# Attention on eight cores: another order of the slots of a head pair, the weight split behind the normalised tiles, and four unplaced tiles of first maxima

### Which function is being tuned?

```python
h = layernorm(x) * ln_scale + ln_bias
c_q, c_kv = h @ w_down_q.T, h @ w_down_kv.T
q = rope(heads(c_q @ w_up_q.T)); k = rope(heads(c_kv @ w_up_k.T)); v = heads(c_kv @ w_up_v.T)
scores = einsum('bhqd,bhkd->bhqk', q, k) / sqrt(64)
out = softmax(scores) @ v          # then @ w_out.T + x
```

### What does the change do?

In `Step`, the 32 maxima of a pair with n >= 2 stand one in each of the slots 1 to 17, then two in three slots, the last in slot 39 (before: four in five slots, 2 to 40); for n = 1 one a slot in 6 to 17, then five in six. The chunks' sums, scaling and output move: those of the pair before's second chunk from slots 11/21 to 8/18, those of the pair's own first chunk from 35/46 to 44 and slot 3 of the next pair; GpSimd's scaling goes from units 4 and 12 to 3 and 14. In the DMA queue, pair 2's q is placed before pair 1's shift. GpSimd's weight split waits for all normalised tiles, and its rows of -1 come behind it. Four of the eight steps of first maxima use unplaced tiles instead of two.

```diff
     def gpsimd(pool):
         t.constants(pool)
 
+        pool.wait_ge(norm_done, TT)
         for o in range(2):
             pool.wait_ge(w_hi, o + 1)
             pool.tensor_tensor(t.w_lo[o][:], w_raw[o], t.w_hi[o][:].bitcast(F32), ALU.subtract).then_inc(t.w_split, 1)
+        pool.wait_ge(t.w_split, 2)
+        t.minus_rows(pool)
...
-def late_slots(n):
-
-    return (LAST_SUMS_AT, LAST_OUT_AT) if n == PAIRS - 1 else (SUMS_AT, OUT_AT)
+def chunk_work(n):
+
+    if n < 0:
+        return []
+    work = [(OUT_AT[1], "out", 2 * n - 2), (SUMS_AT[0], "sums", 2 * n - 1), (OUT_AT[0], "out", 2 * n - 1)] if n else []
+    if n < PAIRS - 1:
+        return work + [(SUMS_AT[1], "sums", 2 * n)]
+    return work[:1] + [(LAST_SUMS_AT[0], "sums", 2 * n - 1), (LAST_OUT_AT[0], "out", 2 * n - 1),
+                       (LAST_SUMS_AT[1], "sums", 2 * n), (LAST_OUT_AT[1], "out", 2 * n)]
+
+
+def chunk_scaled(n, u):
+
+    if n and u == SCALE_AT[0]:
+        return 2 * n - 1
+    if u == (LAST_SCALE_AT if n == PAIRS - 1 else SCALE_AT)[1]:
+        return 2 * n
+    return None
...
         elif n == 1:
-            self.maxima = [0] * 6 + [1, 1, 1, 1, 1, 1, 1, 1, 0] * 4 + [0] * 6
+            self.maxima = [0] * 6 + [1] * 12 + [1, 1, 1, 1, 1, 0] * 4 + [0] * 6
...
         else:
-            self.maxima = [0] * 2 + [1, 1, 1, 1, 0] * 7 + [1, 1, 1, 1] + [0] * 7
+            self.maxima = [0] + [1] * 17 + [1, 1, 0] * 7 + [1] + [0] * 8
...
-        for i in range(2):
-
-            if n >= 1 - i:
-                for slot, part in zip(late_slots(n), ("normalise", "add_y")):
-                    self.vector.setdefault(slot[i] + 1, []).append((part, 2 * n - 1 + i))
+        for slot, kind, c in chunk_work(n):
+            self.vector.setdefault(slot + 1, []).append(({"sums": "normalise", "out": "add_y"}[kind], c))
...
-MOVED_FROM = 2
+MOVED_FROM = 4
...
-SUMS_AT, OUT_AT = (11, 35), (21, 46)
+SUMS_AT, OUT_AT = (8, 44), (18, 3)
...
-SCALE_AT = (4, 12)
+SCALE_AT = (3, 14)
...
-            if 0 < m < EARLY_FROM:
+            if m == 1:
                 place_shift(m - 1)
-            place_wide(m)
-            if m >= EARLY_FROM:
+            place_wide_q(m)
+            if m == 2:
+                place_shift(m - 1)
+            place_wide_k(m)
+            if m > 2:
                 place_shift(m - 1)
             place_rest(m)
...
+
+    def minus_rows(pool):
         for p in range(2):
             for h in range(2):
                 row = slice(shift_row[h], shift_row[h] + 1)
...
-                    for i in range(2):
-                        if n >= 1 - i and u == (LAST_SCALE_AT if n == PAIRS - 1 else SCALE_AT)[i]:
-                            scale(2 * n - 1 + i)
+                    if chunk_scaled(n, u) is not None:
+                        scale(chunk_scaled(n, u))
```

More of the change, by code:

```diff
@@ L390 @@
 AHEAD = 3
-EARLY_FROM = 3
 def which_maximum(r):
@@ L488, in swap, with place_wide_q @@
                     sp.dma_start(swapped[o][i:P:2, :], rot[o][1 - i:P:2, :]).then_inc(swapped_in[o], 16)
-        def place_wide(m):
+        def place_wide_q(m):
             wide = m % AHEAD
@@ L495, in place_wide @@
                 sp.wait_ge(qk_done, 2 * UNITS * (m - AHEAD + 1))
-            q_hi, k_hi = (x[:].bitcast(F32) for x in (swapped if m else first_hi))
+            q_hi = (swapped if m else first_hi)[0][:].bitcast(F32)
             for h in range(2):
@@ L500, in place_wide, with place_wide_k @@
                 sp.dma_start(raw(q_hi_twice[wide][h], other[h]), q_hi[own[h]]).then_inc(kept_placed[h], 16)
+        def place_wide_k(m):
+            wide = m % AHEAD
+            k_hi = (swapped if m else first_hi)[1][:].bitcast(F32)
             sp.wait_ge(hi_done, 2 * (m + 1))
@@ L564, in constants @@
                 pool.memset(k_hi_one[p][h][row].bitcast(F32), -1.0).then_inc(const_set, 1)
-    t.constants = constants
+    t.constants, t.minus_rows = constants, minus_rows
     def gpsimd(pool):
@@ L948, in work_in @@
             def work_in(slot):
[L949 to L952, removed]
+                for at, kind, c in chunk_work(n):
+                    if slot == at:
+                        {"sums": sums, "out": project_out}[kind](c)
                 if n == -1 and slot in FIRST_MAXIMA_AT:
```

### What did one profiled run look like?

How to read it: one execution, slowest core, us unless ns; L and a number is a source line. 1 busy time by engine, 2 the same in 40 slices (tenths; PEclk the granted TensorE clock), 3 DMA queues, 4 the chain that set the end, 5 groups by cost and what they waited for, 6 DMA issues and landing times. The chain is left out here.

```text
span 617.4 us, 6915 instructions; the slowest of 8 cores (612.2 to 617.4 us)
## 1 busy us (share of the span) xinstructions
PE 531.3 (86%) x2302; PEld 281.3 (46%) x2302; DVE 432.8 (70%) x814; ACT 277.5 (45%) x462; POOL 331.4 (54%) x158
## 2 busy tenths in 40 slices
PE   0846796878899989989989989999987997999985
PEld 0524453344445435445535445554444464444553
DVE  5666669547965965975894895764178667887575
ACT  2554543424444444445535444444443214888421
POOL 9300575745867797797797798887915000000000
PEclk9957899979999999999999999999999799999998
DMA  8174740461451262242243143000000000000000
GB/s 214 54 159 133 176 121 0 96 163 68 102 147 68 69 144 96 68 101 86 69 102 74 63 115 92 0 2 0 1 0 2 1 1 1 1 1 1 2 1 17
DMA packets 15957, 40.27 MB, mean 65 GB/s; under 512 B 3617, under 2 KB 6049, under 8 KB 15922
## 3 DMA queue, kind: packets, MB, share of 16 engines
q1 hardware_dynamic: 15922, 39.83, 25.2%
HBM read 6.20 MB, written 0.26 MB: 10 GB/s over the span
## 5 line engine op out<-in xcount | busy, mean ns | idle before, releaser
L598 POOL TENSOR_TENSOR prob_sum<-prob_sum,probs 128x1024 f32<-128x1024 f32 x92 | 239.7, 2605 | 56.4 <-ACT probs L672 49.4
L672 ACT ACTIVATE probs<-ps_s 128x512 f32<-128x512 f32 x256 | 143.9, 599 | 136.1 <-PE ps_s L852 131.6
L744 DVE TENSOR_REDUCE maxima<-ps_p 128x1 f32<-128x512 f32 x224 | 145.1, 682 | 83.7 <-PE ps_p L891 83.6
L860 PE MATMUL ps_o<-probs,v_tm 128*64 128x512 f32 x512 | 126.7, 616 | 0.0
L851 PE MATMUL ps_s<-q_hi_twice,k_hi_lo 128*128 128x512 f32 x256 | 109.9, 429 | 4.6 <-DMA q_lo_shift<-shift_fm 3.1
L891 PE MATMUL ps_p<-k_hi_lo,q_hi_twice 128*128 128x512 f32 x224 | 92.9, 433 | 24.1 <-DVE maxima L744 18.9
L852 PE MATMUL ps_s<-q_lo_shift,k_hi_one 128*128 128x512 f32 x256 | 102.7, 401 | 0.0
L891 PEld LDWEIGHTS ps_p<-k_hi_lo,q_hi_twice 128*128 128x128 f32 x224 | 42.6, 190 | 74.0 <-DVE maxima L744 35.2
L598 POOL TENSOR_TENSOR prob_sum<-probs 128x1024 f32<-128x1024 f32 x16 | 38.8, 2425 | 61.1 <-ACT probs L672 60.9
L1725 POOL TENSOR_TENSOR rest_fm<-h_fm_e,x_fm 128x256 f32<-128x256 f32 x2 | 1.4, 726 | 128.7 <-DVE h_fm_e L1754 128.7
L851 PEld LDWEIGHTS ps_s<-q_hi_twice,k_hi_lo 128*128 128x128 f32 x256 | 49.3, 192 | 38.4 <-issue 21.1
(11 more groups left out here) (274 smaller groups left out, 634.8 us busy)
## 6 DMA issues: line engine op xcount, KB each, us to landing
swapped<-rot SPq DMA_DIRECT2D x30, 256.0 KB, 2.4
q_hi_twice<-swapped SPq DMA_DIRECT2D x28, 256.0 KB, 4.4
k_hi_lo<-rot SPq DMA_DIRECT2D x16, 256.0 KB, 3.7
q_lo_shift<-rot SPq DMA_DIRECT2D x16, 256.0 KB, 4.6
k_hi_lo<-swapped SPq DMA_DIRECT2D x14, 256.0 KB, 3.7
k_hi_one<-swapped SPq DMA_DIRECT2D x14, 256.0 KB, 5.1
q_hi_twice<-q_hi_twice SPq DMA_DIRECT2D x4, 256.0 KB, 4.1
x_tm<-in_x SPq DMA_DIRECT2D x2, 256.0 KB, 3.8
```

The costliest lines, as they stand in the source:

```text
L598: pool.tensor_tensor(prob_sum[c][:], first[:], probs[u % 4][:], ALU.add).then_inc(added, 1)
L672: act.activation(probs[u % 4][:, h], ps_s[:, i % BANKS], ACT.Exp, scale=DH ** -0.5).then_inc(exp_done, 1)
L744: dve.tensor_reduce(maxima[:, c, j:j + 1], ps_p[:, bank], AX.X, ALU.max).then_inc(prep_read[bank], 1)
L860: last = pe.matmul(ps_o[own[h], :], t.v_tm[:, k], probs[u % 4][:, h], start=(k == 0), stop=(k == TT - 1))
```

### What were the times without the change?

| what | value |
|---|---|
| time, median of 3 | 620.21 us (618.52 to 620.40) |
| the profiled execution: its own time, its span | 619.22 us, 617.4 us |
| spans of the cores | 612.2 to 617.4 us |
| busy: TensorE, VectorE, GpSimd, ScalarE | 86%, 70%, 54%, 45% of the span |
| TensorE busy between 180 and 380 us | 46.5 of every 50 us, granted clock 1.00 |
| GpSimd busy there | 41 of every 50 us |
| VectorE's copy of the turned shift (L763), pair 0, pair 3, pair 7 | starts at 59.1, 222.8, 413.9 us |
| mean granted clock of the cores | 0.954 to 0.968 |

### What happened to the run time?

New time over old: 0.9964, so close to no change.

| | before | changed |
|---|---|---|
| time, median | 619.56 us | 617.34 us |
| ratio | | 0.9964, 95% interval 0.9947 to 0.9981 |
| the profiled execution: span of the slowest core | 617.4 us | 615.2 us |
| the same, median of the eight cores' spans | 614.2 us | 609.2 us |

The kernel became 2.2 us faster, 0.36%, where 15 us were forecast. The page of the changed kernel (its slowest core, 0) reads almost as before; TensorE is busy for 88% in place of 86%, and the row of the granted clock (PEclk) now has an 8 in slices 18 and 21, in the middle of the pairs, where it had nines.

What follows compares the result with a forecast made beforehand. The prediction took TensorE as the limit in a middle pair, idling 3.2 us of about 47.8 us. Its sum was 620.2 - 8 - 2 - 3.5 - 1.5 = 605.2 us; it predicted 605.5 us, range 598 to 613.

Steps and rivals of the forecast that it cites:

- the middle pairs: Five pairs with the new order: about half of TensorE's 3.2 us idle a pair goes, 1.6 us each, 8 us.
- the start: Before the projections: weight split behind the normalised tiles' writes, which take 2.6 us, not 6.4; everything after 3.5 us earlier.
- scenario for a slower kernel: TensorE waits on VectorE and GpSimd early in seven pairs, 2 us each; first rotation delayed: 630 us; slower 0.06.
- Pairs 0 and 1: First two pairs: the moved maxima save another 2 us in both together.
- Four unplaced tiles: First maxima: two more unplaced tiles fill TensorE's wait for placed keys, at slow clock, ScalarE waiting later; 1.5 us net.

Runs made afterwards that it cites:

- the new maxima alone: Changed kernel with sums, scaling, normalisation and output back at the slots of the kernel before, new maxima lists kept; median 618.70 us, ratio 0.9877.
- the late chunk alone: Changed kernel with the old maxima lists; sums, scaling and output stay at slot 44, unit 14, slot 3; 613.74 us, ratio 0.9896.

### Why was the prediction wrong?

The forecast was 605.5 us (598 to 613; its terms add up to 605.2); the changed kernel took 617.34 us against 619.56, a ratio of 0.9964 (0.9947 to 0.9981). The direction was right, the size was not (15 us forecast, 2.2 measured), and the term that failed is that of the middle pairs.

**The main cause.** A pair's work is laid out in 48 slots, three to each of 16 units. The new order of these slots does not save time, it costs about 4 us, and this eats most of what the start and the DMA queue bring. With only the order put back, the kernel took 612.54 us, a ratio of 0.9896 (0.9832 to 0.9960) to the one before. From pair 2 to the last exponential the traces have 275.5 us before, 279.7 us changed and 275.5 us with the order put back. The mean span of the cores over all executions behind the ratios is 610.6 us changed and 606.7 us with the order put back.

**The middle pairs: forecast 8 us saved, measured 4.2 us lost.** The step was: TensorE waits 3.2 us a pair for VectorE, half of it goes, in five pairs. TensorE's waits for VectorE did fall by half, from 13.4 to 6.2 us in four pairs, but 3.3 us of waits for ScalarE's exponentials came in, and a pair without any new trouble takes 48.6 us in place of 49.4: 0.8 us saved, not 1.6. The forecast counted with 47.8 us a pair, which mixes pairs of 49.4 us with the shorter pair 6. The fifth of the pairs, pair 6, had nothing to give: TensorE waited 0.5 us in it before, and it takes 44.5 us with either order when no new cost falls on it. The last maximum is issued one slot earlier (39 in place of 40), not two. Two costs were not in the sum, and each core has each of them twice.
- GpSimd, 1.7 us each time. The scaling of a pair's first chunk moved behind the addition of unit 14, at the end of a row of additions that run without a pause and take 3.19 us each on average while VectorE rotates, against 2.4 us alone. The chunk is 1.46 us late for the output matmul at slot 3. With this half of the order alone (old maxima lists) the wait is there in every pair from 3 on, 1.0 us, and pairs go from 48.2 to 49.3 us; with the scaling one unit earlier it is gone and the kernel takes 613.03 us. The prediction looked at VectorE's load only and named a wait on GpSimd only in its scenario for a slower kernel. GpSimd's busy share (41 of 50 us) did not show it: the wait is made by the additions in a row.
- The clock, 1.6 us each time. In two of pairs 2 to 5 TensorE now runs 3.4 us at 1.2 GHz near unit 13; before it never did there. What preceded was a stretch with one wait of 1.55 us for a bank and 0.47 us for an exponential, without the four matmuls of the sums that used to stand in it. With the sums back at slot 35 the wait is 0.7 us and the clock stays full in every middle pair; with either half of the order alone it stays full too. Which of the pairs are hit is not explained, nor which of the two, the longer wait or the missing matmuls, counts for how much.

Neither half of the order costs time by itself: from pair 2 to the last exponential the new maxima alone take 274.0 us and the late chunk alone 276.1, against 275.5. Of the 4.2 us of both together, 0.7 are only an output that moved from pair 0 to pair 7.

**Pairs 0 and 1: forecast 2 us saved, measured about 6.6 in the trace**, 6.1 of them in pair 1. The forecast put them down to the maxima. The larger part comes from a line that the sum had no term for: pair 2's q is placed ahead of pair 1's shift in the DMA queue, which ends a 3.92 us wait of TensorE in pair 1's third unit and the half clock that set in within it (core 2). Of two kernels with the old order of slots and the new start, the one with the old DMA order took 617.17 us and has 59.5 us in pair 1, the one with the new 612.54 and 54.4.

**The start: forecast 3.5 us, traced 3.4.** The first projection begins at 19.5 us in place of 22.9. The mechanism was right, in part. TensorE stood for the normalised tiles while the weight split ran beside their writing, and the split was put behind them: the eight writes of normalised tiles fell from 6.42 to 2.14 us, and the weight split was still in time. The Trainium skill, in "SBUF — State Buffer", section "SBUF: two separate sides", says that VectorE and GpSimd share a pair of ports which an instruction of one of them can hold from its start to its end while the other is blocked. The trace agrees: beside the split two writes took 2.38 us each, about as long as one instruction of the split (2.35 us), and the others 0.33. What the sum left out is that the rows of -1 stood in the way as well: with GpSimd writing them later, VectorE began its eight writes at 9.5 to 10.3 us in place of 10.5 to 11.5, so that about 1 us of the 3.4 is theirs. As time of the kernel only 2.2 us came of the new start together with the four unplaced tiles, 5 us in the forecast (with these alone a ratio of 0.9965, 0.9945 to 0.9986); pairs 0 and 1 take 0.7 us more in that trace.

**Four unplaced tiles: forecast 1.5 us, measured 0.6** (from the first of these matmuls to pair 0, median of the cores, 26.8 us before and 26.2 after, which is within their spread of 26.0 to 27.4). The tiles did fill the wait for placed keys, 0.5 us in place of 1.0 to 1.2, but ScalarE then stood 4.65 us for the last placement before it could take pair 1's projections. The prediction named this and rated it too low.

Beyond that, the time is that of the slowest core. The median core's span fell by 5.0 us in the profiled executions (614.2 to 609.2), the slowest by 2.2 (617.4 to 615.2). From pair 2 on the changed kernel's slowest core lost what all lose (279.6 us, the others 279.5 to 279.8). It was behind by 3.6 us in pairs 0 and 1 (110.7 against a median of 107.1) and by 2.4 us in the layers behind the pairs (163.9 against 161.5).

### What carries over to other kernels?

Moving work to where one engine has room must be costed on every engine that the work passes through, and there by the stretch: an engine that is busy for 80% on average can be late by 1.5 us behind five instructions in a row. Cut the span at a repeated mark (the first exponential of each pair) and compare repeats: 49.4 each against 50.0, 50.2, 48.6, 50.3 shows at once what the averages of the page hide. And time parts of a joined change apart: here one part cost about 4 us while two others gave 6 to 7, and that part's two halves cost nothing one at a time.

### What did the runs show of the hardware?

- A wait of TensorE of 1.55 us, followed by one of 0.47 us, was followed by 3.4 us at half clock in two of four pairs that are otherwise alike (two or three of four with the scaling one unit earlier). In the kernels where that wait was 0.7 us, or 1.3 us with the old maxima lists and the late chunk, it never happened in 32 middle pairs each (8 cores, 4 pairs). In the kernel before, half clock had set in within the wait of 3.92 us in pair 1 (core 2), and the matmuls behind it took 0.63 us each in place of 0.39.
- A stretch at half clock can be nearly free: in the changed kernel no pair behind one had the 1.46 us wait for GpSimd, and where that wait was taken away the slow stretch came in pair 5 instead, at the same 50.2 us.
- GpSimd's additions of 128x1024 took 2.38 us alone and 3.17 to 3.46 us beside VectorE's rotations. VectorE's tile writes of 128x128 (one input from SBUF) took 0.33 us, one every 0.27, and 2.38 us when they met an instruction of GpSimd's weight split, which took 2.35 itself.
